# Silu formed by ScalarE from PSUM instead of VectorE's multiply by tanh + 1, in the first phase of a four-phase vision tower

**Profiler page.** How to read it: one execution, slowest core, us unless ns; L and a number is a source line. 1 busy time by engine, 2 the same in 40 slices (tenths; PEclk the granted TensorE clock), 3 DMA queues, 4 the chain that set the end, 5 groups by cost and what they waited for, 6 DMA issues and landing times. The chain is left out here.

```text
span 3624.7 us, 84806 instructions
## 1 busy us (share of the span) xinstructions
PE 3095.3 (85%) x28268; PEld 2601.4 (72%) x28268; DVE 2563.1 (71%) x7157; ACT 1337.0 (37%) x3352; POOL 1537.9 (42%) x3695
## 2 busy tenths in 40 slices
PE   4999999999999999994899999799999999924444
PEld 3788888888888788874566666589999999813333
DVE  4778777887777766664777777666666666566666
ACT  1343344433434334440222222234444334335554
POOL 3555555555555555550555555411111111123333
PEclk9999999999999999997999999999999999956667
DMA  3111111111111111101011111111111111122221
GB/s 84 39 35 35 37 40 40 35 34 37 40 40 33 37 37 40 40 12 26 27 33 30 33 30 33 39 36 36 36 36 37 36 37 36 30 83 68 68 68 57
DMA packets 252925, 146.05 MB, mean 40 GB/s; under 512 B 140740, under 2 KB 241732, under 8 KB 252772
## 3 DMA queue, kind: packets, MB, share of 16 engines
q1 hardware_dynamic: 252868, 145.34, 15.3%
HBM read 100.16 MB, written 38.67 MB: 38 GB/s over the span
## 5 line engine op out<-in xcount | busy, mean ns | idle before, releaser
L479 PE MATMUL bank<-a_xf_t,a_w_gu 96*128 96x256 f32 x1568 | 378.8, 385 | 7.1 <-ACT a_xf_t L762 0.7
L479 PEld LDWEIGHTS bank<-a_xf_t,a_w_gu 96*128 96x128 f32 x1568 | 284.6, 191 | 51.2 <-DVE a_gated L957 18.5
L1776 POOL TENSOR_TENSOR c_r<-c_mv,c_eps 128x1 f32<-128x1 f32 x98 | 18.5, 189 | 657.7 <-DVE c_mv L1799 657.7
L1280 PE MATMUL bank<-b_w,b_y_t 96*128 96x384 f32 x784 | 287.8, 489 | 1.7 <-ACT b_y_t L1340 1.7
L1321 ACT ACTIVATE b_gelu<-b_z 128x384 f32<-128x384 f32 x196 | 102.4, 523 | 448.6 <-DVE b_z L1447 448.6
L533 PE MATMUL bank<-a_w_tok,a_pixels 128*128 128x192 f32 x1176 | 206.0, 333 | 35.1 <-DVE keep L943 33.9
L1995 PE MATMUL bank<-d_ident,d_xq 112*96 112x112 bf16 x224 | 27.4, 304 | 238.1 <-DVE d_xq L2125 238.1
L533 PEld LDWEIGHTS bank<-a_w_tok,a_pixels 128*128 128x128 f32 x1176 | 194.8, 194 | 40.1 <-DVE keep L943 33.9
L1003 DVE TENSOR_TENSOR a_scores<-bank,a_mask 128x384 f32<-128x384 f32 x392 | 190.5, 547 | 41.9 <-PE bank L491 41.7
L1311 PE MATMUL bank<-b_w,b_g_t 128*128 128x192 f32 x1176 | 209.4, 328 | 0.7 <-ACT b_g_t L1332 0.7
L491 PEld LDWEIGHTS bank<-a_qk_t 16*128 16x128 f32 x2352 | 171.2, 187 | 44.4 <-DVE a_scores L1003 25.6
(11 more groups left out here) (316 smaller groups left out, 8717.0 us busy)
## 6 DMA issues: line engine op xcount, KB each, us to landing
residual<-a_h_new SPq DMA_DIRECT2D x49, 192.0 KB, 2.1
b_h_in<-residual SPq DMA_DIRECT2D x98, 96.0 KB, 1.9
residual<-b_h_new SPq DMA_DIRECT2D x98, 96.0 KB, 1.7
c_h_in<-residual SPq DMA_DIRECT2D x196, 48.0 KB, 2.1
c_h_res<-residual SPq DMA_DIRECT2D x196, 48.0 KB, 2.0
residual<-c_h_new SPq DMA_DIRECT2D x196, 48.0 KB, 1.9
d_h_in<-residual SPq DMA_DIRECT2D x28, 336.0 KB, 3.8
d_h_again<-residual SPq DMA_DIRECT2D x28, 336.0 KB, 3.6
```

The lines of the kernel that those rows point to most:

```text
L479: last = pe.matmul(gu_p[j % 2][:, part * N2:(part + 1) * N2], w_gu[:, k, part, j * 128:(j + 1) * 128], xf_t[:, k, :], start=(k == 0), stop ...
L1280: last = pe.matmul(up_p[half], y_t[:, p, k, :], w1[:, k, half * HALF:(half + 1) * HALF], start=(k == 0), stop=(k == KT - 1))
```

**Old kernel.**

| | before |
|---|---|
| median of 3 runs | 3629.77 us (3624.01 to 3629.85) |
| profiled execution | 3626.49 us, span 3624.7 us |
| TensorE matmul busy | 3095.3 us (85%) |
| VectorE busy | 2563.1 us (71%) |
| ScalarE busy | 1337.0 us (37%) |
| GpSimd busy | 1537.9 us (42%) |
| stretch 500 to 1299 us (inside phase A) | PE 773.54, DVE 625.54, ACT 311.93, POOL 446.44 us busy of 799.00 |

**Reference program.**

```python
x_norm = rmsnorm(x, ln_w)
latent = jax.nn.silu(x_norm @ w_comp)                      # 192 -> 128
qkv = latent @ w_qkv
q = rope(rmsnorm(q, qn_w)); k = rope(rmsnorm(k, kn_w))
q_f = jax.nn.elu(q) + 1.0; k_f = jax.nn.elu(k) + 1.0       # needs exp
params = (latent @ w_reso).reshape(Bx, Lx, H, 4)           # sigmoid of each
...
attn_out = out @ w_proj * jax.nn.silu(latent @ w_outgate)
x = x + attn_out
xn = rmsnorm(x, ffn_ln_w)
ffn_out = jax.nn.silu(xn @ w1) * (xn @ w2) @ w3            # 192 -> 512 -> 192
return x + ffn_out
```

**Patch.** Three ScalarE activations change from `Tanh` with scale 0.5 to `Silu`, and write the tile that VectorE's `scalar_tensor_tensor` wrote before; those VectorE instructions, their tiles and their semaphores are gone. The scalings by 0.5 of the weights are gone too. The `Tanh` of `reso`, the `Exp` of the features, and the small `Tanh` of the base gate stay as they are. VectorE now waits for `act_read` ahead of `qk_n`, and ahead of `attn`.

```diff
-            nc.scalar.mul(w_lat[:], w_lat[:], 0.5).then_inc(prep_a, 1)
-            nc.scalar.mul(w_down[:], w_down[:], 0.5).then_inc(prep_a, 1)
-            act.wait_ge(prep_a, 6)
...
-            def tanh_up(n, j):
+            def silu_up(n, j):
                 act.wait_ge(gu_done, (n - 1) * GJ + j + 1)
-                nc.scalar.activation(up_tanh[:, j, :], gu_p[j % 2][:, 0:N2], ACT.Tanh, scale=0.5)\
-                    .then_inc(gu_tanhed, 1)
+                reuse(act, gated_ready, (n - 1) * GJ + j + 1, GJ)
+                nc.scalar.activation(up_silu[:, j, :], gu_p[j % 2][:, 0:N2], ACT.Silu).then_inc(silu_ready, 1)
...
-                    nc.scalar.activation(lat_tanh[:], lat_p, ACT.Tanh, scale=0.5).then_inc(lat_tanhed, 1)
+                    nc.scalar.activation(lat[:], lat_p, ACT.Silu).then_inc(lat_ready, 1)
...
-                        nc.scalar.activation(gate_tanh[:, c, :], vg_p[c][:, D:2 * D], ACT.Tanh, scale=0.5)
+                        if c == 0:
+                            reuse(act, attn_ready, n)
+                        nc.scalar.activation(out_gate[:, p, c, :], vg_p[c][:, D:2 * D], ACT.Silu)
...
             def gated_ffn(n, j):
 
-                dve.wait_ge(gu_tanhed, (n - 1) * GJ + j + 1)
-                stt(up_silu[:, j, :], up_tanh[:, j, :], 1.0, gu_p[j % 2][:, 0:N2], ALU.add, ALU.mult)\
-                    .then_inc(silu_ready, 1)
                 dve.wait_ge(silu_ready, (n - 1) * GJ + j + 1)
                 tt(gated[:, j, :], up_silu[:, j, :], gu_p[j % 2][:, N2:2 * N2], ALU.mult)\
                     .then_inc(gated_ready, 1)
...
-                    dve.wait_ge(lat_tanhed, n)
-                    stt(lat[:], lat_tanh[:], 1.0, lat_p, ALU.add, ALU.mult).then_inc(lat_ready, 1)
...
-                        if step < C:
-
-                            dve.wait_ge(act_read, (n - 1) * 2 + step + 1)
-                            stt(out_gate[:, p, step, :], gate_tanh[:, step, :], 1.0, vg_p[step][:, D:2 * D],
-                                ALU.add, ALU.mult).then_inc(gate_ready, 1)
                         steps_v.wait(dve)
                         link(stt(r, half, 1.5, r, ALU.add, ALU.mult))
                     for c in range(C):
+                        dve.wait_ge(act_read, (n - 1) * 2 + c + 1)
```

More of the change, by code:

```diff
@@ L270, in phase_a @@
         xn_t = sb("xn_t", [KP, KT, N2])
-        lat_tanh = sb("lat_tanh", [LAT, N2])
         lat = sb("lat", [LAT, N2])
@@ L283, in phase_a @@
         reso = sb("reso", [FC, C, H, 4])
-        gate_tanh = sb("gate_tanh", [FC, C, D])
         out_gate = sb("out_gate", [FC, 2, C, D])
@@ L306, in phase_a @@
         xf_t = sb("xf_t", [KP, KT, N2])
-        up_tanh = sb("up_tanh", [128, GJ, N2])
         up_silu = sb("up_silu", [128, GJ, N2])
@@ L341, in phase_a @@
         lat_done = s("latent_projected")
-        lat_tanhed = s("latent_tanh")
         lat_ready = s("latent_ready")
@@ L348, in phase_a @@
         qkn_ready = s("qk_normed")
-        gate_ready = s("out_gate_ready")
         qkc_ready = s("qk_cos_part")
@@ L380, in phase_a @@
         gu_done = s("gate_up_done")
-        gu_tanhed = s("up_tanh")
         silu_ready = s("up_silu")
@@ L620, in body @@
                     pe.wait_ge(act_read, n * 2)
-                    pe.wait_ge(gate_ready, n * 2)
                     for c in range(C):
@@ L696, in body @@
                 if s3:
-                    tanh_up(s3[0], 0)
+                    silu_up(s3[0], 0)
                 if s2:
@@ L700, in body @@
                 if s3:
-                    tanh_up(s3[0], 1)
+                    silu_up(s3[0], 1)
                 if s2:
@@ L711, in body @@
                 if s3:
-                    tanh_up(s3[0], 2)
+                    silu_up(s3[0], 2)
                 if s1:
@@ L719, in body @@
                 if s3:
-                    tanh_up(s3[0], 3)
+                    silu_up(s3[0], 3)
                 if s1:
@@ L930, in _ @@
                 prep(ts(w_comp[:, k, :], w_comp[:, k, :], col[:, 0, k:k + 1], None, ALU.mult))
-                prep(ts(w_proj[:, k, :], w_proj[:, k, :], col[:, 1, k:k + 1], 0.5 * D ** 0.5, ALU.mult, ALU.mult))
+                prep(ts(w_proj[:, k, :], w_proj[:, k, :], col[:, 1, k:k + 1], D ** 0.5, ALU.mult, ALU.mult))
                 prep(ts(w_gu[:, k].rearrange("p a b -> p (a b)"), w_gu[:, k].rearrange("p a b -> p (a b)"),
@@ L981, in body @@
                     tt(h[:, p], tok_p, b_tok[:].unsqueeze(1).broadcast_to([FC, C, D]), ALU.add).then_inc(h_ready, 1)
-                if s1:
-                    n, p = s1
-                    dve.wait_ge(lat_tanhed, n)
-                    stt(lat[:], lat_tanh[:], 1.0, lat_p, ALU.add, ALU.mult).then_inc(lat_ready, 1)
                 if s0:
@@ L1109, in body @@
                     dve.wait_ge(or_ready, n)
+                    dve.wait_ge(act_read, n * 2)
                     reuse(dve, hx_ready, n, 1)
```

**Outcome.** New time over old: 1.0311, so slower.

The changed kernel takes 3737.40 us (median of 4 runs, 3731.26 to 3757.61) against 3629.03 us before (median of 4 runs): 108 us slower, ratio 1.0311 (95% interval 1.0269 to 1.0354). Its clock was also the lowest of the four: the mean granted clock over the span was 0.923, where the others had 0.927 to 0.931, and the kernel before 0.937.

A forecast was written before the change was run, and what follows sets the result against it. The prediction took phase A to be bound by TensorE's fixed order. Per step, 2.3 us late minus 1.0 us regained plus 0.5 us for loads gave 1.8 us, x 49 = 88 us, or 3718 us, range 3630 to 3810 us.

The forecast's parts named there:

- TensorE's order bounds the phase, and a late signal moves it: Phase A, steps of about 32.6 us: TensorE nearly always runs in fixed order, so every late ready signal moves the phase.
- The fourth feed-forward gate and ScalarE's copies of the features behind it come 2.3 us late: ScalarE around Exp: two loads of 1.28 us less 0.27 us to spare delay the copies of `a_qk_f` by 2.3 us.
- Eight switches a step: ScalarE in each phase A step: Silu's tables hold neither Exp nor, likely, Tanh, so eight switches, 10.3 us of loads.
- The alternative named beside it: ScalarE in phase A: Silu shares its tables with Tanh alone, two loads a step remain, time near 3694 us; no separate chance.
- 0.5 us a step for loads around the small Tanh: ScalarE in each phase A step: loads around the small Tanh reach the first gated product, adding 0.5 us.
- TensorE regains its 1.0 us wait for the attention output in each step: Phase A, before `a_o`: VectorE comes about 0.9 + 0.3 us earlier, of which TensorE can use its wait, 1.0 us.

**Why the total was right, and which steps of it were not.**

The cause of the loss is that Exp needs other tables than Silu. In each of the 49 steps ScalarE loads tables twice, 1.28 us each, right around the Exp of the features. The chain from Exp to TensorE's transposes of the features has no room for that: TensorE's wait there grew from 8.0 to 116.4 us. With only these two loads added, the kernel before went from 3629.0 to 3779.7 us; with the loads alone taken away (Tanh in Silu's place), the changed kernel went from 3737.4 to 3594.3 us. The forecast was 3718 us, and 3737.4 us were measured.

**TensorE's order bounds the phase, and a late signal moves it.** This held. The last result of the phase came 131.4 us later in the profiled executions, and the phases behind it took the same time as before.

**The fourth feed-forward gate and ScalarE's copies of the features behind it come 2.3 us late, 113 us in 49 steps.** This term was right in place and size: the wait is 2.30 us in a step of the trace, and 116.4 - 8.0 = 108.4 us in all. It was got from one load's duration at the kernel's start (1.28 us), twice, less the 0.27 us for which ScalarE had idled there. ACTIVATE, load and ACTIVATE follow with gaps of 0.02 us (a gate's activation ends at 625.91, the load runs from 625.93 to 627.21, Exp starts at 627.23).

The Trainium skill, page "ScalarE: Activation LUTs", section "What ACT_TABLE_LOAD costs", gives 1283 ns for the load, which the trace has to the nanosecond, and adds a drain of about 1380 ns for 2.66 us in all per switch. Here no such drain shows next to the loads in the loop; the switch costs 1.3 us, and the measurement decides.

**Eight switches a step, because Silu shares tables neither with Exp nor with Tanh.** This step failed in its second half. There were two a step (98 loads in the loop and one at its start): Silu and the small Tanh activations run without a load between them. The total survived, since all but the two loads around Exp had been given no time of their own, or only the 0.5 us of the next step. The alternative named beside it, that Silu shares tables with Tanh alone and two loads a step remain, is what happened; it had been given 3694 us, and that was 43 us too low.

**0.5 us a step for loads around the small Tanh.** Wrong: there are no such loads. What filled that place is TensorE's clock, which the sum left out. Once a wait of 2.3 us stands in every step, the granted clock between 500 and 1300 us is 0.94 instead of 0.99, and the same 28268 matmuls keep TensorE busy for 3149.6 us instead of 3095.3: 54.3 us, 1.1 us a step, in the profiled execution. That this hangs on the wait was shown by filling it: with transposes repeated in the wait, the clock was 0.99, and the kernel became 28.5 us faster (3708.9 us) for 86.7 us of added work. It was shown a second time without added work on TensorE: with the fourth gate back on Tanh, the wait was 50.7 us in all, the clock was 0.99 and TensorE busy for 3108.0 us. The Trainium skill, page "TensorE: Matmul & The Clock Gate", section "Part 1: The HAM clock gate", says that the engine's default is throttled and that activity releases it; the trace agrees, 0.94 with the idle and 0.99 with it filled. How a wait of 2.3 us leads there is not shown: in the step that was looked at the clock fell at about 646 us, 15 us behind the wait, and TensorE had worked without a gap in between.

**TensorE regains its 1.0 us wait for the attention output in each step.** Half right. The wait did vanish in the step that was looked at, but over the phase it had been 45.3 us, not 49, and it only fell to 19.5 us; with Tanh in Silu's place, so without the loads, it fell to 30.4 us. Two things made the gain smaller. The sum had two of the four silu multiplies ahead of `a_o`, the attention output, and in the kernel before there is one; the second stands behind it:

```profile
611.15 0.41 DVE L954 SCALAR_TENSOR_TENSOR a_up_silu<-a_up_tanh,bank 128x256 f32<-128x256 f32 x1
...
614.41 0.62 DVE L1083 TENSOR_TENSOR a_o<-bank,a_den 128x192 f32<-128x192 f32 x2
614.95 0.41 DVE L954 SCALAR_TENSOR_TENSOR a_up_silu<-a_up_tanh,bank 128x256 f32<-128x256 f32 x1
```

And the four `a_qk_s` multiplies of a step, which stand ahead of `a_o`, took 620 ns each instead of 537, with the loads and without them: 0.33 us a step given back. Why they became slower is not shown. In all, the multiplies taken from VectorE were worth 34.7 us (3594.3 against 3629.0 us), where 49 us had been counted.

The balance of the profiled executions closes: + 108.4 us (features) - 25.8 us (attention output, 45.3 to 19.5) + 54.3 us (longer matmuls) - 6.4 us (the gate matmuls' waits, 7.1 to 0.7) = 130.5 us, and the spans differ by 131.1 us. This execution was the longest of four and had the lowest clock; if the waits were the same in the median one, the lower clock cost about 32 us there (an estimate: the waits come to 108.4 - 25.8 - 6.4 = 76.2 us, and the medians differ by 108.4). The forecast had 113 us for the wait, 49 us of gain and 24.5 us for loads that do not exist. So its total was near in part by luck: the overrated gain (49 for 26 us) pulled it down, and the made-up cost stood in the place of the missed one, that of the clock.

The new waits of VectorE for ScalarE, 88.5 us ahead of the gated products, look like a cause and are not one. With Tanh in Silu's place, so without the loads, 34.3 us of them remain, and that kernel is faster than the one before. The other 54.2 us go with the loads. The kernel before has such a wait as well, for ScalarE's tanh, and with the two loads alone put in it grew by about as much, from 16.1 to 72.2 us.

What stays open, besides the clock's way of falling and the slower `a_qk_s`: two parts that were measured apart, the loads alone (+150.7 us) and the change without them (-34.7 us), give 116.0 us, 7.6 us more than the whole, 108.4 us. In the profiled executions they give 151.7 - 35.8 = 115.9 us, 15.2 us less than the whole, 131.1 us. The runs of the changed kernel spread over 26 us, so this can't be read further.

**What to carry to other kernels.**

Before a function on ScalarE is exchanged for a more direct one, list the functions of the whole loop in ScalarE's order and ask which share tables; one Exp between two Silus cost 2 x 1.28 us in each step here, and 150.7 us in all when nothing else was changed, against 0.7 us a step gained by emptying VectorE. If a switch can't be avoided, put it where ScalarE waits anyway: with only the gate behind Exp put back on Tanh, the second load moved to ahead of the latent's Silu, where ScalarE idled, and 71 us went (3666.4 us), though a multiply was back on VectorE. And where a fully loaded TensorE gets a new wait in every step, look for slower matmuls too: here they cost half as much as the wait itself in the profiled execution (54.3 to 108.4 us), and by the estimate above less in the median one. The kernel with the moved load is still 37 us slower than the one before (3666.4 against 3629.0 us): no arrangement with Silu that was tried here paid.

**What the runs showed of the hardware.**

- Silu and Tanh run without a table load between them, Exp and Tanh too, but Exp and Silu need one. So a Tanh can stand next to either: with the gate behind Exp back on Tanh, the load moved to another place by itself.
- A load is issued ahead of the wait of the activation that needs it. With the fourth gate back on Tanh, the load began at 670.18 us and took 1.28 us, and ScalarE then idled 2.02 us before the latent's Silu at 673.49. There the load cost nothing; by its length, 1.3 us of waiting ahead of an activation would be enough (an estimate).
- Useless transposes (86.7 us of them) in a TensorE wait shortened the kernel by 28.5 us, as the granted clock between 500 and 1300 us rose from 0.94 to 0.99.
- VectorE's `a_qk_s` multiplies took 620 ns instead of 537 in the changed kernel, with the same operands and shapes; the runs don't show why.
